# DLRM tower: nine tables picked by one-hot products instead of ten, tables staged in a buffer of vectors, and another order of the first tiles

### Which function is being tuned?

```python
e = jnp.stack([tbl_0[ids[:, 0]], ..., tbl_25[ids[:, 25]]], axis=1)
sd = jnp.einsum('bfd,bd->bf', e, dense)
ss = jnp.einsum('bfd,bgd->bfg', e, e)
pairs = ss[:, iu, ju]                      # iu, ju = triu_indices(26, k=1)
h = jnp.concatenate([dense, sd, pairs, dense], axis=1)
h = jnp.maximum(h @ W_top1 + b_top1, 0.0)  # 607 x 512
h = jnp.maximum(h @ W_top2 + b_top2, 0.0)  # 512 x 256
y = h @ W_top3                             # 256 x 1
```

### What was edited?

Table 9 is no longer picked. Four tables are picked in the first round and nine in every later one, so the picking steps fall from 634 to 578 (two matmuls each), the units of one-hot columns from 146 to 134, and the gathers rise from 270 to 282 (22 for each of the first two tiles, 17 for each later one). The one-hot buffers go from four to six, those of ids from two to three, those of gathered rows from 19 to 25. All nine tables are staged in three places in the third buffer of vectors, and the buffer of its own for the large ones is gone; all are loaded ahead of the weights of the tower. VectorE splits tables 0 to 6 before it keeps the first gram, and tables 7 and 8 after its fold. All 32 picking steps of the first round come before the first gram, none of the next; 24 instead of 16 follow it.

```diff
--- before.py
+++ after.py
@@ -26,7 +26,7 @@
 FILLS = QUADS // PER_FILL
 
 
-PICKED = [25, 0, 7, 15, 16, 21, 1, 2, 6, 9]
+PICKED = [25, 0, 7, 15, 16, 21, 1, 2, 6]
 ROWS = 1250
 PARTS = 10
 ROWS_PER_PART = ROWS // PARTS
@@ -40,31 +40,33 @@
 TILES_IN_ALL = 16
 ROUNDS_IN_ALL = TILES_IN_ALL // 2
 
-EXTRA = [4, 1, 0, 1, 0, 1, 0, 0]
+EXTRA = [5, 0, 0, 0, 0, 0, 0, 0]
 
 
 STREAM = [(r, i, c) for r in range(ROUNDS_IN_ALL) for i in range(NP - EXTRA[r]) for c in range(PARTS_OF[i])]
 UNITS = [(r, i, h) for r in range(ROUNDS_IN_ALL) for i in range(NP - EXTRA[r]) for h in range(2)]
 UNIT_AT = {u: n for n, u in enumerate(UNITS)}
-UNIT_BUFFERS = 4
+UNIT_BUFFERS = 6
 STAGES = 3
 EVEN_ROWS = 112
 COUPLES = [(r, j) for r in range(ROUNDS_IN_ALL) for j in range((NP - EXTRA[r] + 1) // 2)]
 COUPLE_AT = {c: n for n, c in enumerate(COUPLES)}
-IDS_BUFFERS = 2
+IDS_BUFFERS = 3
 
 
 
 GAP_Z, GAP_A, GAP_B, GAP_C, GAP_D, GAP_E = range(6)
 GAPS = 6
 AHEAD = 8
-BEHIND_FIRST_GRAM, BEHIND_GRAM = 16, 5
+BEHIND_FIRST_GRAM, BEHIND_GRAM = 24, 5
 ROUND_END = [sum(1 for (q, _, _) in STREAM if q <= r) for r in range(ROUNDS_IN_ALL)]
 
 
 def picks_before_gram(t):
 
     r = t // 2
+    if t == 0:
+        return ROUND_END[0]
     if r + 1 == ROUNDS_IN_ALL:
         return len(STREAM)
     return ROUND_END[r] + AHEAD + (t % 2) * (ROUND_END[r + 1] - ROUND_END[r]) // 2
@@ -74,7 +76,7 @@
 
     behind = BEHIND_FIRST_GRAM if t == 0 else BEHIND_GRAM
     if t == 0:
-        return [16, 16, 16, AHEAD, 0, behind]
+        return [16, 8, 8, 0, 0, behind]
     n = picks_before_gram(t) - picks_before_gram(t - 1) - (BEHIND_FIRST_GRAM if t == 1 else BEHIND_GRAM)
     n = max(n, 0)
     return [0, n // 4, n // 4, n - n // 4 * 2 - n // 7, n // 7, behind]
@@ -86,7 +88,7 @@
         PICK_AT.append(min(PICK_AT[-1] + _share, len(STREAM)))
 
 GROUP = 4
-ROW_BUFFERS = 19
+ROW_BUFFERS = 25
 LANDINGS = 10
 
 
@@ -130,6 +132,11 @@
 def built_before_gram(t):
 
     return min(units_used(t, GAP_D) + UNIT_BUFFERS, len(UNITS))
+
+
+def first_round(i):
+
+    return min(r for r in range(ROUNDS_IN_ALL) if i < NP - EXTRA[r])
 
 
 def units_through(n):
@@ -217,12 +224,9 @@
         y = sb("y", [P, TILES])
         idb = [sb(f"idb{b}", [P, 2, WIDE], I32) for b in range(IDS_BUFFERS)]
         onehot = [sb(f"onehot{b}", [ROWS_PER_PART, PARTS // 2, WIDE], F32R) for b in range(UNIT_BUFFERS)]
-
-        staged = sb("staged", [ROWS_PER_PART, PARTS, P])
         early = vecs[2][:, :, :].rearrange("p b v -> p (b v)")
-        table = [early[0:ROWS_PER_PART, (i % STAGES) * PARTS_OF[i] * P:(i % STAGES + 1) * PARTS_OF[i] * P].rearrange(
-            "p (c d) -> p c d", d=P) for i in range(SMALL_TABLES)]
-        table += [staged[:, :, :] for i in range(SMALL_TABLES, NP)]
+        stages = [early[0:ROWS_PER_PART, k * PARTS * P:(k + 1) * PARTS * P] for k in range(3)]
+        table = [stages[i % STAGES][:, 0:PARTS_OF[i] * P].rearrange("p (c d) -> p c d", d=P) for i in range(NP)]
         parts = [sb(f"parts{i}", [ROWS_PER_PART, PARTS_OF[i], 2, P], F32R) for i in range(NP)]
 
         turned = [pb(f"turned{b}", [P, GROUP, P]) for b in range(2)]
@@ -325,9 +329,9 @@
 
             def load_table(i):
 
-                if i >= STAGES and i != SMALL_TABLES:
-
-                    sp.wait_ge(last_kept, i - STAGES + 1 if i < SMALL_TABLES else i)
+                if i >= STAGES:
+
+                    sp.wait_ge(last_kept, i - STAGES + 1)
                 src = tables[PICKED[i]].rearrange("(p c) d -> p c d", c=PARTS_OF[i])
 
                 sp.dma_start(table[i][0:EVEN_ROWS, :, :], src[0:EVEN_ROWS, :, :]).then_inc(table_landed[i], 16)
@@ -346,12 +350,15 @@
             sp.dma_start(ident[:, :], eye).then_inc(eye_landed, 16)
             load_table(2)
             load_table(3)
+            load_ids(2)
             load_table(4)
-            load_ids(2)
+            load_ids(3)
             load_table(5)
             load_dense(1)
-            load_ids(3)
             load_table(6)
+            load_ids(4)
+            load_table(7)
+            load_table(8)
             sp.dma_start(w1d2, w1_dense.rearrange("(a p) n -> p a n", a=2)).then_inc(w1d_landed, 16)
             sp.dma_start(w1p[:, :, :], w1_pairs.rearrange("(c p) n -> p c n", c=CHUNKS)).then_inc(w1p_landed, 16)
             sp.dma_start(w2s[:, :, :], w2.rearrange("(c p) n -> p c n", p=P)).then_inc(weights_landed, 16)
@@ -359,18 +366,13 @@
                 sp.dma_start(b1s[:, :], b1.rearrange("(c p) -> p c", p=P)).then_inc(weights_landed, 16)
             sp.dma_start(b2s[:, :], on_all(b2)).then_inc(weights_landed, 16)
             sp.dma_start(w3s[:, :], on_all(w3.rearrange("n o -> (n o)"))).then_inc(weights_landed, 16)
-            asked = 4
+            asked = 5
             for t in range(TILES):
                 if 1 < t + 1 < TILES:
                     load_dense(t + 1)
                 while asked < len(COUPLES) and units_through(asked - IDS_BUFFERS) <= built_before_gram(t):
                     load_ids(asked)
                     asked += 1
-                if t == 0:
-                    load_table(7)
-                if t == 1:
-                    load_table(8)
-                    load_table(9)
 
             sp.wait_ge(y_ready, TILES)
             sp.dma_start(out_v, y[:, :]).then_inc(stored, 16)
@@ -409,10 +411,13 @@
 
             def keep_picked(n):
 
-                r, _ = COUPLES[n]
+                r, j = COUPLES[n]
                 members = couple_members(n)
 
                 act.wait_ge(onehot_used, units_through(n))
+                if (r, j) == (1, 0):
+
+                    act.wait_ge(last_kept, NP)
                 low = VECS - 1 - members[-1]
                 for s in range(2):
                     src = picked[n % 2][:, 0:len(members), s, :].rearrange("p v (j q) -> p j q v", j=4)
@@ -467,15 +472,17 @@
                 split_first(5)
                 keep_turned(0, 2)
                 keep_turned(0, 3)
+                split_first(6)
                 keep_ended(0, GAP_B, GAP_C)
                 for g in range(4, len(groups_of(0))):
                     keep_turned(0, g)
+                    if g == 4:
+                        split_first(7)
                 keep_ended(0, GAP_D)
                 keep_gram(act, nc.scalar.copy, 0, ACT_QUADRANTS, gram_kept_act)
-                keep_held(0, GAP_B, GAP_C, GAP_D)
+                split_first(8)
                 pack(0)
                 keep_held(0, GAP_E)
-                split_first(6)
                 keep_pairs(0)
 
             def slot(t):
@@ -485,23 +492,17 @@
                 keep_turned(t, 2)
                 keep_turned(t, 3)
                 keep_ended(t, GAP_B, GAP_C)
-                if t == 1:
-                    split_first(7)
                 for g in range(4, len(groups_of(t))):
                     keep_turned(t, g)
                 keep_ended(t, GAP_D)
                 keep_gram(act, nc.scalar.copy, t, ACT_QUADRANTS, gram_kept_act)
                 keep_held(t, GAP_A, GAP_B, GAP_C, GAP_D)
-                if t == 1:
-                    split_first(8)
                 pack(t)
                 if t == 1:
                     act.wait_ge(weights_landed, 16 * WEIGHT_DMAS)
                 relu_h1(t - 1)
                 keep_ended(t, GAP_E)
                 keep_held(t, GAP_E)
-                if t == 1:
-                    split_first(9)
                 keep_pairs(t)
 
             def last_slot():
@@ -593,31 +594,32 @@
             dve.wait_ge(zeroed, 1)
 
             dve.wait_ge(rowid_landed, 32)
-            built = 0
-            for i in range(SMALL_TABLES):
-                build(built)
-                build(built + 1)
-                built += 2
+            first_tables = NP - EXTRA[0]
+            for i in range(first_tables):
+                build(2 * i)
+                build(2 * i + 1)
                 split_last(i)
-            dve.wait_ge(last_kept, SMALL_TABLES)
-            nc.vector.memset(vecs[2][:, :, VECS:SLOTS], 0.0).then_inc(zeroed, 1)
-            for u in range(built, built_before_gram(0)):
+            build(2 * first_tables)
+            split_last(4)
+            build(2 * first_tables + 1)
+            build(2 * first_tables + 2)
+            split_last(5)
+            for u in range(2 * first_tables + 3, built_before_gram(0)):
                 build(u)
+            split_last(6)
             keep_blocks(0)
             fold(0)
+            split_last(7)
+            split_last(8)
+            dve.wait_ge(last_kept, NP)
+            nc.vector.memset(vecs[2][:, :, VECS:SLOTS], 0.0).then_inc(zeroed, 1)
 
             for t in range(1, TILES):
                 if t == 1:
                     dve.wait_ge(w1d_landed, 16)
                     nc.vector.tensor_tensor(w1d[:, :], w1d2[:, 0, :], w1d2[:, 1, :], ALU.add).then_inc(w1d_summed, 1)
-                    split_last(6)
-                if t == 2:
-                    split_last(8)
-                    split_last(9)
```

(4 more changed lines are left out.)

### What did one profiled run look like?

The page is one execution under the profiler, slowest core; times in us unless marked ns, Lnnn a source line. Parts: engine busy times, 40 slices in busy tenths (PEclk is TensorE's granted clock), DMA queues, the critical chain, the costliest instruction groups (busy, mean ns, idle before and its releaser), DMA issues.

```text
span 412.0 us, 10695 instructions
## 1 busy us (share of the span) xinstructions
PE 356.2 (86%) x4290; PEld 341.7 (83%) x4290; DVE 302.2 (73%) x826; ACT 175.5 (43%) x443; POOL 266.6 (65%) x274
## 2 busy tenths in 40 slices
PE   0767186869899999999899999999999999999867
PEld 0666176868898999999899999998999999898856
DVE  3897357837878979887888968888898879874250
ACT  1352053444354445353534445444445353454551
POOL 5777737767557676777777775767776757667000
PEclk9999778898999999999999999999999999999997
DMA  6999616545434252325443443335242433312000
GB/s 139 236 224 248 136 27 141 127 114 75 95 65 78 77 89 56 84 64 106 78 88 74 88 101 59 84 69 104 71 100 56 103 72 82 81 27 53 15 2 1
DMA packets 25157, 36.97 MB, mean 90 GB/s; under 512 B 6515, under 2 KB 18931, under 8 KB 25108
## 3 DMA queue, kind: packets, MB, share of 16 engines
q1 hardware_dynamic: 16468, 18.58, 23.2%
q0 software_dynamic: 8640, 17.71, 17.4%
HBM read 36.26 MB, written 0.01 MB: 88 GB/s over the span
## 4 chain that ended last, share of the span: by engine, by line
PE 54%; DVE 21%; DMA 9%; issue 7%; SPq 5%; ACT 4%; DVEq 0%
PE picked L657 18%; DVE onehot L562 17%; PE gram L713 11%; PE pre L669 8%; PE small L680 6%; PE turned L694 5%; DMA idb<-in_picked_ids 5%; PE pre L666 3%; DMA vecs<-in_table 3%; DVE blocks L298 2%; ACT blocks L298 1%; PE small L726 1%; SPq L360 1%; DMA staged<-in_table 1%; ACT parts L397 1%
## 5 line engine op out<-in xcount | busy, mean ns | idle before, releaser
L387 POOL DMA_INDIRECT rows<-in_table,idx x270 | 266.3, 986 | 114.8 <-issue 71.3
L657 PE MATMUL picked<-onehot,parts 125*128 125x256 f32 x1268 | 171.6, 292 | 23.8 <-DVE parts L549 17.6
L657 PEld LDWEIGHTS picked<-onehot,parts 125*128 125x128 f32 x1268 | 160.8, 197 | 25.5 <-issue 18.6
L562 DVE TENSOR_SCALAR onehot<-idb,rowid_small 125x256 fp32r<-125x256 int32 x384 | 117.7, 380 | 30.7 <-DMA idb<-in_picked_ids 21.0
L713 PE MATMUL gram<-vecs 128*59 128x54 f32 x2048 | 64.4, 222 | 20.6 <-DVE blocks L298 16.8
L713 PEld LDWEIGHTS gram<-vecs 128*59 128x59 f32 x2048 | 60.5, 137 | 25.0 <-issue 15.2
L562 DVE TENSOR_SCALAR onehot<-idb,rowid_large 125x256 fp32r<-125x256 int32 x250 | 76.5, 380 | 4.2 <-PE picked L657 4.2
L298 ACT COPY blocks<-gram 27x216 f32<-27x216 f32 x160 | 52.7, 329 | 52.7 <-PE gram L713 47.8
L406 ACT COPY vecs<-turned 128x512 f32<-128x512 f32 (+2 forms) x82 | 42.5, 570 | 67.1 <-PE turned L694 67.1
L298 DVE COPY blocks<-gram 27x216 f32<-27x216 f32 x96 | 36.1, 385 | 29.1 <-PE gram L713 27.0
L669 PE MATMUL pre<-pairs,w1p 117*128 117x128 f32 x360 | 50.0, 275 | 0.0
(11 more groups left out here) (48 smaller groups left out, 126.6 us busy)
## 6 DMA issues: line engine op xcount, KB each, us to landing
idb<-in_picked_ids SPq DMA_DIRECT2D x35, 256.0 KB
rows<-in_table,idx POOLq DMA_INDIRECT x270
vecs<-in_table SPq DMA_DIRECT2D x6, 448.0 KB
staged<-in_table SPq DMA_DIRECT2D x4, 560.0 KB
dense_rows<-in_dense SPq DMA_DIRECT2D x16, 64.0 KB
w1p<-in_w_pairs SPq DMA_DIRECT2D x1, 702.0 KB
late<-in_w_dense SPq DMA_DIRECT2D x1, 512.0 KB, 11.4
w2s<-in_w SPq DMA_DIRECT2D x1, 512.0 KB
```

Source lines behind the costliest of these rows:

```text
L387: pool.indirect_dma_start(rows[:, n % ROW_BUFFERS, :], None, tables[f], bass.IndirectOffsetOnAxis(ap=idx[:, t, f:f + 1], axis=0),).then_in ...
L562: last = nc.vector.tensor_scalar(onehot[u % UNIT_BUFFERS][:, c, :], idb[n % IDS_BUFFERS][0:ROWS_PER_PART, i % 2, :], rowid[i][:, at:at + 1 ...
L657: last = nc.tensor.matmul(dst, parts[i][:, c, a, :], onehot[u % UNIT_BUFFERS][:, c % half, :], start=(c == 0 and a == 0), stop=(c == PARTS ...
```

### How fast was the old version?

| what | value |
|---|---|
| time, median of 3 runs | 415.45 us (414.87 to 416.08) |
| the profiled execution: its own time | 413.78 us |
| its span on the core | 412.0 us |
| TensorE matmul busy | 356.2 us (86%) |
| VectorE busy | 302.2 us (73%) |
| GpSimd busy | 266.6 us (65%) |
| ScalarE busy | 175.5 us (43%) |
| picking matmuls, of TensorE | 1268, 171.6 us |
| gathers | 270 |

### What happened to the run time?

Run time went down by 5.8%.

| | before | after |
|---|---|---|
| time, median | 415.16 us (414.24 to 416.08, 4 runs) | 391.4 us (388.29 to 393.52, 4 runs) |
| ratio | | 0.9422, 95% interval 0.9352 to 0.9491 |
| profiled execution: own time, span | 413.78, 412.0 us | 393.52, 391.4 us |
| TensorE matmul busy | 356.2 us | 341.7 us |
| TensorE not busy | 55.8 us | 49.7 us |

The account below looks back on a forecast made before the run. TensorE was taken to bound the steady part, VectorE's waits the start. Span 412 less 8.5 (steady) and 11 (start) is 392.5 us; 3.4 from span to median makes 396, GpSimd's holds 397 us; range 390 to 407.

Parts of the forecast that it names:

- The steady part: 40 picking steps fewer, 8.5 us: Rounds after the first: 80 fewer picking matmuls save TensorE 9.6 us, eight more rows to turn give back about 1 us.
- The start: third gram 11 us earlier, near 97 us: Start of the kernel: with no table staged and split between second and third gram, the third comes some 11 us earlier.
- VectorE holds the first gram, by ids and by its own units, and 4 us come back: Before the first gram: a third ids buffer and 14 units instead of 18 let VectorE keep it about 4 us earlier.
- GpSimd holds the end now and then: Towards TensorE's end: 282 gathers take GpSimd 363 us and now and then hold TensorE, moving the forecast from 396 to 397 us.
- The sum: 19.5 us saved, 3.4 us from span to time, 1 us for GpSimd, 397 us: Whole kernel: span 412 - 8.5 - 11 = 392.5 us, median 3.4 us above it, so 396; with GpSimd, 397 us.
- The way to be slower: Start: VectorE waits for tables 7, 8 and tower weights, 15 us; with GpSimd's gathers pacing the rest, 420 us; slower 0.08.

### Why was the prediction right, and where its steps were off?

The change replaces the tenth picked table by gathers, picks fewer tables in the first round, stages all tables in a buffer of vectors ahead of the weights, and deepens three sets of buffers. It took 391.4 us instead of 415.2, a ratio of 0.942 (0.935 to 0.949).

The main cause is that the tenth table is gone, and the second one the third buffer of ids. Put into the kernel before alone, nine tables gave 396.4 us where that kernel took 412.8 on the same chip, 16.4 us less; with the third ids buffer and the earlier load of ids as well it took 385.1, 11.4 us less again. With the third ids buffer alone taken out of the changed kernel, that kernel was about 7 us slower (396.2 us beside some 389 on that chip). What the change holds beyond these two costs some 4 to 5 us (a ratio of 0.942 beside 0.931).

- **The steady part: 40 picking steps fewer, 8.5 us.** Right in size, by two effects that nearly cancel. From the second half of the third gram to that of the last, the chain takes 278.2 us instead of 286.8, 8.6 us less. TensorE is busy 48 to 49 of every 50 us in it. With nine tables alone the part took 277.4 us, 9.4 us less; the third ids buffer brought it to 274.6, since ids had been on the chain once a round; and the deeper one-hot buffers, as told below, take 3 us back.
- **The start: third gram 11 us earlier, near 97 us.** Right in cause, and in size for the traced execution, where it starts at 97.2 instead of 108.0 us. That execution is the longest of four. In a kernel that differs only in having 19 row buffers, and takes the same time, it starts at 93.9 us, 14.1 us earlier, so for a middling execution the term was about 3 us too small. The tenth table was the larger piece: in the kernel before, the ninth had to leave the only staging buffer first, and the load (4.65 us), ScalarE's part and VectorE's part followed one after the other on the chain. With nine tables alone the third gram came at 100.6 us, 7.4 us earlier, while the second came no earlier.
- **VectorE holds the first gram, by ids and by its own units, and 4 us come back.** The size holds in the trace (the first gram's matmuls end at 49.4 instead of 53.5 us) by luck of the execution, as they end at 46.3 us in the kernel with 19 row buffers; and the limit is another one. In the changed kernel VectorE has built and split all it must by 38.3 us and then waits 7.2 us for the gram. The gram waits for the 22 gathered rows of each sample: the chain shows a gather that lands 9.65 us after its issue, and TensorE stands still 4.30 us for it ahead of the last three rows. GpSimd's gathers land in 7.2 to 8.4 us in the first 20 us, while the DMA engines move 195 GB/s in all (230 in the next 25 us), and in a median of 2.6 us from 100 us on. This agrees with the Trainium skill, DMA: Bandwidth & Descriptors, section "Queues, rings and completion order": each DMA engine takes turns between the queue rows that it has work for, a packet at a time. Between 20 and 45 us the packets of the plain loads' queue took 84.4% of the 16 engines' time and those of the gathers' 21.4% (they overlap); no run here shows the single turns. In the kernel before with nine tables and the third ids buffer, 20 rows a sample and six tables in the first round let the first gram start at 38.8 us, 22 and four at 40.4, and the whole took 2.1 us more, with intervals that overlap.
- **What the ids buffer does.** The prediction saw a wait of VectorE. In the kernel before with nine tables that is what it is: TensorE stood still for 8.5 us between the halves of the first gram, and for less than 0.2 us with the third buffer. In the changed kernel the same buffer keeps SyncE's row of orders moving: with two, the ids of a later pair of tables wait until 35.4 us for their place, and the table loads behind them are issued 7.0 us later. ScalarE, which splits the eighth table ahead of the first tile's last rows, waits 5.86 us for it, and the first gram starts at 46.6 us.
- **GpSimd holds the end now and then.** Wrong. It has indeed hardly a pause left: 282 gathers at about 1.26 us in a row, from 3.5 to 360.3 us of 391.4. But from 100 us to the end TensorE never waits for a row, and with 19 row buffers instead of 25 the time stayed (ratio 0.943 beside 0.942). The 1 us put on for it was 0.
- **What was not seen: deeper one-hot buffers cost.** VectorE builds the units (half tables of one-hot columns) that the order of the program puts ahead of a gram, and only then copies the gram's first blocks out. Six buffers move two more units there. In every second tile it then builds the 20 columns of two large tables in one go, in 6.33 us, and the gram's second half waits 0.86 us for the blocks; with four buffers it is 10 columns, 3.10 us and 0.28 us of wait. The timeline of VectorE, and that of TensorE, in the changed kernel (start, us, ..., idle before and what ended it), and then both lines of the same tile with four buffers:

```profile
198.86 6.33 DVE L563 TENSOR_SCALAR onehot<-idb,rowid_large 125x256 fp32r<-125x256 int32 x20
205.23 1.08 DVE L302 COPY blocks<-gram 27x216 f32<-27x216 f32 x3
```

```profile
206.15 1.94 PE L715 MATMUL gram<-vecs 128*59 128x54 f32 x64 [0.86 <-DVE blocks L302]
```

```profile
196.17 3.10 DVE L563 TENSOR_SCALAR onehot<-idb,rowid_large 125x256 fp32r<-125x256 int32 x10
...
200.23 1.94 PE L715 MATMUL gram<-vecs 128*59 128x54 f32 x64 [0.28 <-DVE blocks L302]
```

  With four buffers the same part of the chain took 275.2 us, against 277.7 to 278.2 in three traces with six, and the whole had a ratio of 0.936 (0.930 to 0.942) to the kernel before, beside 0.942 (0.935 to 0.949).
- **The sum: 19.5 us saved, 3.4 us from span to time, 1 us for GpSimd, 397 us.** 5.6 us too long. The 3.4 us compare a median with one short execution (an execution's own time lies 1.8 us above its span before, 2.1 to 2.2 after), but to add them is the same as to take the saving off the median of before, so the term does no harm. What fell short is the saving: 20.6 us between the two traces, 23.8 between the medians. The sum left out the part behind the last gram, 1.2 us, put 1 us on for GpSimd, and had the start of the longest execution, about 3 us less than that of a middling one.
- **The way to be slower** (VectorE waits for tables seven and eight and for the weights, 15 us) did not happen: VectorE starts the columns of the second tile at 57.4 us, and is busy 23.0 of the 25 us from 50 to 75.

Still open: of the 4 to 5 us by which the change stays behind nine tables with the third ids buffer, about 3 us lie in the steady part and go with the deeper one-hot buffers, and by the traces about 3 us lie at the start, of which the larger first gather is 1.4. In the times none of these is clear of the noise. The rest of the start (the staging in the third buffer of vectors, the order of the loads, the places of the splits and of the picking steps) was not tried by itself, and what it costs or gives is not shown.

### What carries over to other kernels?

Before adding buffers, look at what stands in order ahead of the next engine's release: a deeper buffer on a producer that works by program order moves its release later, and a deeper buffer whose producer hardly waits for a place (at most 0.5 us at a time here) does nothing. A load that waits for its buffer on a shared issuing engine holds up every load behind it, so the price of one buffer too few can be paid by other data, as it was here. Taking one of several inputs off a one-place staging ring may be worth more than its arithmetic: here 7.4 us at the start came on top of 9.4 us in the steady part.

### What did the runs show of the hardware?

In the changed kernel gathers landed 7.2 to 8.4 us after their issue in the first 20 us, beside plain loads, one that was issued at 32.4 us took 9.65 us, and between 100 and 350 us they took a median of 2.6 us, 3.4 at most, at 71 to 86 GB/s in all. Between 25 and 50 us the mean granted clock was 0.66, so TensorE ran part of that stretch at 1.2 GHz and part at 2.4. It was idle there for gathered rows, 4.83, 2.27 and 4.30 us; the clock was 1.00 between 25 and 27.5 us, 0.50 between 30 and 32.5, 0.50 again between 40 and 45, and 1.00 between 50 and 52.5, after TensorE had been busy with the gram. The first gram's 128 matmuls took 5.78 us, and 4.13 us in a tile at the full clock. The Trainium skill, TensorE: Matmul & The Clock Gate, section "What's actually happening", says that idling puts the clock down to 1.2 GHz and work brings it back to 2.4; the trace agrees.
